# A planner that knows table loads, GpSimd's waking and VectorE's holds: the order of a gated attention and mixture-of-experts kernel, written anew

**Trace summary.** How to read it: one execution, slowest core, us unless ns; L and a number is a source line. 1 busy time by engine, 2 the same in 40 slices (tenths; PEclk the granted TensorE clock), 3 DMA queues, 4 the chain that set the end, 5 groups by cost and what they waited for, 6 DMA issues and landing times. The chain is left out here.

```text
span 639.1 us, 11631 instructions
## 1 busy us (share of the span) xinstructions
PE 461.8 (72%) x3058; PEld 400.6 (63%) x3058; DVE 485.3 (76%) x1002; ACT 345.9 (54%) x1106; POOL 370.5 (58%) x370
## 2 busy tenths in 40 slices
PE   0056073883989588927899879887989999788660
PEld 0045042743977488717878777887679889688660
DVE  4998999799899969994899789976997755212231
ACT  5328419807871699167927982886245544343320
POOL 2102701482377827783478777877875776755551
PEclk9986595885889789967999899988997999999976
DMA  6410111117632843166536671798197555787974
GB/s 238 117 66 0 52 24 66 34 43 209 183 97 76 258 130 109 47 171 183 165 111 194 185 204 54 201 231 263 44 288 204 145 158 171 204 239 216 279 204 157
DMA packets 68847, 96.21 MB, mean 151 GB/s; under 512 B 11256, under 2 KB 39048, under 8 KB 68784
## 3 DMA queue, kind: packets, MB, share of 16 engines
q1 hardware_dynamic: 57040, 69.88, 36.3%
q0 software_dynamic: 11456, 25.59, 15.2%
q10 hardware_dynamic: 288, 0.00, 0.0%
HBM read 69.30 MB, written 26.71 MB: 150 GB/s over the span
## 5 line engine op out<-in xcount | busy, mean ns | idle before, releaser
L652 POOL DMA_INDIRECT ybuf<-yr,xr x149 | 157.0, 1053 | 107.5 <-ACT yr L1025 66.7
L644 POOL DMA_INDIRECT rows_in<-xn,idx x128 | 154.8, 1209 | 40.3 <-issue 39.6
L1129 PE MATMUL ps_g<-xrT,wq 128*128 128x128 f32 x1192 | 159.7, 292 | 5.3 <-ACT xrT L1011 5.3
L1129 PEld LDWEIGHTS ps_g<-xrT,wq 128*128 128x128 f32 x1192 | 153.6, 209 | 8.6 <-ACT xrT L1011 7.6
L879 DVE TENSOR_TENSOR eo<-sil,ps_g 128x512 f32<-128x512 f32 (+1 forms) x108 | 72.4, 675 | 103.5 <-ACT sil L1004 103.1
L1162 PE MATMUL ps_y<-w2s,eo 128*128 (+1 forms) x852 | 122.8, 289 | 24.7 <-DVE eo L879 9.8
L1162 PEld LDWEIGHTS ps_y<-w2s,eo 128*128 128x128 f32 x852 | 110.3, 199 | 38.4 <-issue 30.8
L1004 ACT ACTIVATE sil<-ps_g 128x512 f32<-128x512 f32 (+1 forms) x108 | 62.9, 587 | 86.7 <-PE ps_g L1129 69.1
L732 DVE TENSOR_TENSOR prod<-xn,ct 128x512 f32<-128x512 f32 (+21 forms) x144 | 93.5, 653 | 7.4 <-ACT xn L935 5.9
L737 DVE TENSOR_REDUCE sc<-prod 128x64 f32<-128x512 f32 (+21 forms) x144 | 92.8, 649 | 0.0
L764 DVE TENSOR_TENSOR pv<-ex,ct 128x512 f32<-128x512 f32 (+21 forms) x144 | 88.0, 651 | 2.1 <-ACT ex L971 1.7
(11 more groups left out here) (107 smaller groups left out, 530.1 us busy)
## 6 DMA issues: line engine op xcount, KB each, us to landing
wq<-wall SPq DMA_DIRECT2D x149, 256.0 KB, 3.3
xr<-rows_in SPq DMA_DIRECT2D x149, 65.0 KB, 3.0
xo<-ybuf POOLq DMA_DIRECT2D x10, 512.0 KB, 8.2
xt<-in_x SPq DMA_DIRECT2D x7, 512.0 KB, 4.0
ct<-in_ctx SPq DMA_DIRECT2D x7, 512.0 KB, 4.8
out<-xo SPq DMA_DIRECT2D x7, 512.0 KB, 4.8
xo<-x POOLq DMA_DIRECT2D x5, 512.0 KB, 6.4
ybuf<-yr,xr POOLq DMA_INDIRECT x149
```

The source lines that it names most:

```text
L644: pool.indirect_dma_start(rows_in, bass.IndirectOffsetOnAxis(ap=idx[:, c % 2, k, t:t + 1], axis=0), xn2[:, c % XN, k, t], None).then_inc(s ...
L652: pool.indirect_dma_start(ybuf, bass.IndirectOffsetOnAxis(ap=xr_i[:, BLOCK[c, r + a] % XG, D + 1:DW], axis=0), yr[:, i % YR, a], None, bou ...
L1129: last = nc.tensor.matmul(ps_g[n % 2][:, q // HC, q % HC, a * P:(a + 1) * P], wq[:, b % WR, q * P:(q + 1) * P], xrT[:, i % 3, a * P:(a + 1 ...
```

**Old kernel.**

- runs, median (lowest to highest): 638.81 us (637.63 to 642.07)
- the profiled execution: 640.83 us
- its span, first to last instruction: 639.1 us
- busy: DVE, PE, POOL, ACT: 485.3, 461.8, 370.5, 345.9 us
- mean granted clock of TensorE: 0.885 of 2.4 GHz
- moved by DMA: 96.21 MB, mean 151 GB/s

**Task.**

```python
# attention inside each token
scores = jnp.einsum('bsqd,bskd->bsqk', qh, kh) / math.sqrt(hd)      # q = layernorm(x), k = v = ctx
attn = jax.nn.softmax(where(mask, scores, NEG_INF), axis=-1)
x = x + jnp.tanh(g_xattn[0]) * einsum('bsqk,bskd->bsqd', attn, vh)
# experts, on xf = layernorm(x)
rw, sel = jax.lax.top_k(xf @ router_w.T + experts_bias, 2)          # of E = 8
eo = jax.nn.silu(einsum('td,edh->teh', xf, w1)) * einsum('td,edh->teh', xf, w3)
moe_out = einsum('te,teh,ehd->td', cw, eo, w2)                      # H = 256
x = x + jnp.tanh(g_ffn[0]) * (moe_out + shared_out)
```

**Modification.** Only `planned()` changes. `URG` and `AHEAD` have new numbers throughout (one row of each is shown). Some durations are new, most by a few hundredths of a us. Four rules are added: the first `sil` after an `exp` costs 1.34 us more (ScalarE's table load, until now inside the time of `exp`); a POOL scatter or post that begins after an idle time begins 0.5 us later; one that would begin inside a DVE product begins when that ends; and DVE, after three units of `pv`, `add` or `x1` in a row, takes another kind if one can begin.

```diff
-        URG = {('sp', 'load'): 3.6, ('sp', 'result'): 5.1, ('sp', 'block'): 5.8, ('sp', 'zero'): 5.0,
+        URG = {('sp', 'load'): -4.2, ('sp', 'result'): 5.4, ('sp', 'block'): 0.7, ('sp', 'zero'): 5.3,
...
-        AHEAD = {'tr': 0, 'sil': 0.4, 'eo': 0.2, 'upR': 3.0, 'inv2': 0.2, 'scatter': 3.0, 'down': 0.2,
+        AHEAD = {'tr': 0.2, 'sil': 0, 'eo': 0.2, 'upR': 1.5, 'inv2': 0.2, 'scatter': 0.4, 'down': 0,
...
-        drawn = []
+        drawn, locked, table = [], [0., 0.], [None]
+        PAIRED = ('pv', 'add', 'x1')
+        WAIT, RUN = .5, 3
+        run = [0]
...
-            put("act", "exp", ("exp", c), share_of(c, 1.5, 1.6), waits(("sub", c, 1)))
+            put("act", "exp", ("exp", c), share_of(c, 1.5, 1.26), waits(("sub", c, 1)))
...
-                pick = min((h for h in some if h[0] <= soonest + AHEAD.get(h[1], .01)),
-                           key=lambda h: (URG[engine, h[1]], h[0]))
+                some = [h for h in some if h[0] <= soonest + AHEAD.get(h[1], .01)]
+                if engine == "dve" and run[0] >= RUN:
+                    some = [h for h in some if h[2][0] not in PAIRED] or some
+                pick = min(some, key=lambda h: (URG[engine, h[1]], h[0]))
...
+            if key[0] in ("exp", "sil"):
+                dur += 1.34 * (key[0] == "sil" and table[0] != "sil")
+                table[0] = key[0]
+            if engine == "pool" and key[0] in ("scatter", "post"):
+                at += WAIT * (at > free.get(engine, 0.) + .05)
+                for a, b in (locked,):
+                    if a <= at < b:
+                        at = b
+            if engine == "dve":
+                paired = key[0] in PAIRED
+                run[0] = run[0] + 1 if paired else 0
+                if key[0] == "qk":
+                    locked[:] = [at, at + diagonal(key[1], key[2]) if key[2] < NH else at]
+                elif paired:
+                    locked[:] = [locked[0] if run[0] > RUN else at, at + dur]
```

More of the change, by code:

```diff
@@ L118, in planned @@
-        AHEAD = {'tr': 0, 'sil': 0.4, 'eo': 0.2, 'upR': 3.0, 'inv2': 0.2, 'scatter': 3.0, 'down': 0.2,
-                 'upS': 0.8, 'scores': 0.8, 'gather': 0, 'block': 3.0, 'chain': 0.4, 'turn': 0, 'post': 0,
-                 'back': 0.4, 'exp': 0.4, 'ln1b': 0.8, 'sums': 0, 'inv1': 3.0, 'sum': 0, 'ln1a': 1.5,
-                 'residual': 0.8, 'result': 0.4, 'values': 0.8, 'tab': 0, 'xrT': 0.2}
+        URG = {('sp', 'load'): -4.2, ('sp', 'result'): 5.4, ('sp', 'block'): 0.7, ('sp', 'zero'): 5.3,
+               ('sp', 'back'): 4.9, ('dve', 'ln1a'): 1.7, ('dve', 'scores'): 11.7, ('dve', 'values'): 4.0,
+               ('dve', 'sum'): 6.2, ('dve', 'chain'): 2.8, ('dve', 'eo'): -3.3, ('dve', 'xo'): 5.7,
+               ('dve', 'mix'): 0.7, ('dve', 'tab'): 2.7, ('pool', 'inv1'): 1.0, ('pool', 'inv2'): 4.3,
+               ('pool', 'scatter'): 2.9, ('pool', 'post'): 6.0, ('pool', 'gather'): 1.2,
+               ('act', 'nsum'): 4.3, ('act', 'scaled'): 0.3, ('pool', 'residual'): 7.2, ('act', 'ln1b'): 3.8,
+               ('act', 'exp'): 2.3, ('act', 'chain'): 2.1, ('act', 'again'): 2.7, ('act', 'sil'): -3.0,
+               ('act', 'xrT'): -1.8, ('act', 'yr'): -1.4, ('pe', 'sums'): -12.0, ('pe', 'chain'): -1.0,
+               ('pe', 'turn'): -2.4, ('pe', 'upR'): 0.8, ('pe', 'upS'): 5.5, ('pe', 'down'): -5.6}
@@ L122, in planned @@
+        AHEAD = {'tr': 0.2, 'sil': 0, 'eo': 0.2, 'upR': 1.5, 'inv2': 0.2, 'scatter': 0.4, 'down': 0,
+                 'upS': 1.5, 'scores': 3.0, 'gather': 0, 'block': 0, 'chain': 0, 'turn': 0, 'post': 0.2,
+                 'back': 0.2, 'exp': 0.8, 'ln1b': 0, 'sums': 0.4, 'inv1': 0.4, 'sum': 1.5, 'ln1a': 1.5,
+                 'residual': 0.4, 'result': 1.5, 'values': 0, 'tab': 0.4, 'xrT': 0.8}
         HOP = .15
@@ L209, in planned @@
             for h in halves:
-                put("act", "chain", ("ln2b", c, h), 1.2, waits(("inv2", c)) + free_xn)
+                put("act", "chain", ("ln2b", c, h), 1.54, waits(("inv2", c)) + free_xn)
             for h in halves:
@@ L220, in planned @@
             put("act", "chain", ("tanh", c), .25, waits(("top2", c)))
-            put("act", "chain", ("share", c), .45, free_xn)
+            put("act", "chain", ("share", c), .58, free_xn)
             put("pe", "chain", ("rank", c), share_of(c, .15, .28), waits(("top2", c)))
-            put("dve", "chain", ("pos", c), share_of(c, .8, .5), waits(("rank", c)))
+            put("dve", "chain", ("pos", c), share_of(c, .65, .34), waits(("rank", c)))
             put("dve", "tab", ("tab", c), 2.5, waits(("pos", c)))
@@ L297, in planned @@
                 else:
-                    put("dve", "xo", ("xo", i), .48, waits(("down", n)))
+                    put("dve", "xo", ("xo", i), .4, waits(("down", n)))
             elif key[0] == "down":
```

28 lines of the change are left out of this document (14 added, 14 removed).

**Effect.** Run time went down by 0.88%.

The changed kernel takes 634.39 us (median of 20 runs, 631.28 to 638.36), the kernel before on the same chip 640.83 (20 runs, 634.53 to 644.94). The ratio is **0.9912 [0.9886, 0.9938]**, 5.6 us on 640.8 (the medians alone are 6.4 us apart). The forecast was 631, the range 618 to 643. The profiled execution took 636.66 us.

A forecast was written before the change was run, and what follows sets the result against it. Neither DVE (485.3 of 639.1 us) nor PE (461.8) bounds the whole: PE from 450 to 535 us, a chain of waits in the last 34. -9.0 + 1.5 = -7.5 from 640.83 gives 633.3, at the median 631; range 618 to 643.

The forecast's parts named there:

- its third rival: Whole kernel: no change, tail's gain paid back by transfers and half the earlier gain lost; 636 to 639, chance 0.32.
- its own stretch: The forecast's own range of times, 625 to 634 us, chance 0.40.
- the transfers' cost: Last 30 us: the later read-back shares DMA with output and POOL's accumulating DMAs; 1.5 us, bounds 0 and 6.8.
- The gain at chunk 8's last sum: PE: chunk 8's last sum ends at 502.4 instead of 515.1, by 2.7 + 6 + 4 us.
- R17's: Chunk 4: R17 goes up on PE ahead of the turns; saves 6 of DVE's 8.1 us wait, bounds 0 and 8.1.
- Chunk 6's norm: POOL: fewer posts before the norm, some 9 us; 4 us reach DVE's gates, bounds 0 and 9.
- From R53 on: PE's tail: R53 up at 530.5 against 527.27 before, then 22 steps of 3.64 us, R75 at 610.6.
- No wait at R58 for `zero`: R58's blocks land near 545 and PE comes to R58 at 548.7: no wait, by 4 us.
- the last block's rows no longer in the chain: Tail: with the read-back behind block 148, the last rows land in 3 to 6 us instead of 12.73.
- Holds at nothing: DVE's product rows cut to 3 units, costed at nothing; POOL's excess of 38.7 us lies over 268 us idle.
- The rival that I built on it: Half of POOL's 38.7 us excess goes, end 9.7 us earlier: 621; chance 0.13 together with more DVE waits going.
- The slower rival: Chunk 8's chain too far back on PE: 641 to 646; last sum at 516 means 1% slower; chance 0.15.

The follow-up runs named there:

- Experiments 1: Kernel before, with only the read-backs of chunks 6 and 7 moved behind the last block on SP, their additions behind R74's gate: 638.01 us, ratio 0.9955.
- experiment 3: Changed kernel, with chunk 5's second accumulating DMA behind POOL's last posts and chunk 5's output behind chunk 8's read-back on SP: 629.20 us, ratio 0.9837.
- experiment 2: Changed kernel, with the read-backs of chunks 6 and 7 ahead of block 144 again and their additions where they stood: 636.04 us, ratio 0.9934.
- experiment 4: Changed kernel, with sums and next scores behind each chunk's last `pv`, so DVE's product rows run up to 20 units: 654.47 us, ratio 1.0205.

**Why the prediction was right, and where it was not.**

The forecast's net, -7.5 us, came out as -5.6 us by the ratio and -4.2 between the two spans. The direction was right. Two terms were off, in opposite senses, so that the time came out so near is in part luck. As a plain number, 634.39 lies in the stretch that the prediction gave to its third rival (634 to 640); but the three runs that it started from had a median of 638.81 and not 640.8, and 5.6 us under that is 633.2, in its own stretch.

**The term that was mis-sized is the transfers' cost, 1.5 us.** It measured 25.8 - 18.5 = 7.3, just past the far bound of 6.8 that I had kept, and over the 24 us that I had named as a sign of being wrong. I had asked what 2 MB cost in bandwidth, and they cost little: 194 GB/s in the last 26 us, as before. What they did was stretch one accumulating DMA from 10.0 to 12.49 us. POOL came to the DMA that waits for it 9 us sooner, and its fixed order turned the two into 6.14 us for five posts that had nothing to do with it. I had listed POOL's accumulating DMAs among the sharers and not asked what stood behind them. Experiments 1, 2 and 3 show it from three sides. The rival "the tail's gain is paid back" had this part right; the rule behind it (the Trainium skill, DMA: Bandwidth & Descriptors, "Issuing engines are not separate DMA queues") agrees with the stretched transfer, 12.49 us beside the read-back against 10.0, but experiment 3 shows that 4 to 5 of the 7.3 us can be avoided by order alone, so most of it was not the bytes.

**The gain at chunk 8's last sum was 17.3 us, not 12.7.** Up to there DVE is busy for 445.5 us instead of 449.7, and idle for 52.3 instead of 65.4. Of its steps, R17's is right in sum only: its 8.1 us wait went, and undoing the place costs 4.6 us, but alone it brings nothing. The wait hung on chunk 4's norm, and that came 12 us earlier because DVE, and with it ACT's exponential, came to chunk 4 some 16 us earlier. I had looked at R17 and not at DVE's list some 50 us ahead of it. That this order alone would bring it was not tried. Chunk 6's norm, for which I took 4 us, came 14 us earlier (404 instead of 418), but chunk 6's scatters end where they did (462 and 461), held in part by accumulating DMAs that wait 1.5 and 3.9 us on POOL, so not all of it arrived.

**From R53 on.** Predicted 530.5 and 3.64 a pair; measured 523.55, then 26.5 us instead of 21.8 for six steps, as DVE's gates wait for down products in turn with the last shared pairs' evacuations, and 3.63 a step after that. So the last product came at 609.1, predicted 611.6. No wait at R58 for `zero`: right. R73's turn without a wait, the last block's rows no longer in the chain: right.

**Holds at nothing**: right as a term, not as a fact. Scatters went from 1209 to 1155 ns, posts from 1053 to 1062, 5.8 us less in sum over the whole span. But the hold is there: the issues that meet a two-input product of DVE carry the excess of 38.7 us that I had found (39.0 by the count under experiment 4), and 33.9 are left in the changed kernel, because each product holds by itself and their number is the same. The rule of the Trainium skill (SBUF — State Buffer, "Who interferes with whom"), that a VectorE instruction with two SBUF inputs contends with a GpSimd instruction that reads SBUF, agrees with this. The rival that I built on it did not occur: it wanted half of the excess to go when the rows were broken, and an eighth went. I had also read the 2.000 us of the earlier trace rows as an issue beside a long row of `pv` and `add`; it stands beside a single `x1`. The slower rival needed the last sum behind 516; it came at 498.

In sum, up to the last product 11.5 us instead of 9.0 (4.6 more at the last sum, 2.3 more up to R53, 4.7 back in the steps behind it), and behind it 7.3 instead of 1.5: a time near the forecast, from a sum in which two terms missed.

**What to carry to other kernels.**

When a transfer is moved into the last stretch, don't price its bytes but look down each in-order queue for a DMA that waits for another's landing, and list what stands behind it: here one such instruction held five posts for 6.14 us, and putting it last made a faster kernel than the planner's own. When an engine's mean is above its median, look at what its neighbours did during each long instruction: a mean that an experiment leaves unchanged shows only that what was varied does not matter. When a wait ends on a gate, follow it two steps back and see what else waits for the same thing; if more does, moving the gate alone only splits the wait (8.1 us into 3.0 + 2.8 + 1.8). A planner's rules and its tuned numbers are one object: each half alone was 2 to 5% slower than the kernel before.

**What the runs showed of the hardware.**

An accumulating DMA of 512 KB from POOL took 12.49 us to land beside a 2 MB read-back, where the same one took 10.0 us in the kernel before and 9.5 in experiment 2, and its dependent follower kept POOL from issuing for 6.14 us. An indirect issue of POOL that is 0.13 us under way inside a wide DVE instruction with both inputs in SBUF ends, in 79 of 101 cases of the kernel before, 0.80 to 0.90 us after that instruction (mean 1.36 us against 0.99 for all others). Rows of such products of 3 or of up to 20 units leave the means of the issues the same (1155 and 1151 ns, 1062 and 1060 ns). A reload of ACT's table takes 1.28 us in both kernels, 18 of them in both, so counting them changed their place and not their number.
